# Moving relu features of a second-layer block from VectorE to GpSimd, and a gate bias out of the matmuls

**Profiler page.** One profiled execution on the slowest core, in us unless ns is written; L12 is line 12 of the kernel. 1 busy time (PEld: TensorE's weight loads), 2 busy tenths in 40 slices (PEclk: granted clock), 3 DMA queues, 4 the chain that ended last, 5 costly groups with the idle time before them and its releaser, 6 DMA issues.

```text
span 1539.9 us, 25266 instructions
## 1 busy us (share of the span) xinstructions
PE 1316.7 (86%) x6313; PEld 595.1 (39%) x6313; DVE 1341.6 (87%) x3714; ACT 1177.4 (76%) x1354; POOL 415.4 (27%) x623
## 2 busy tenths in 40 slices
PE   3798687878765999899999899998999998999997
PEld 2466455555541233333333333333333333333333
DVE  4686687878768899999999999999999999999987
ACT  1566576777626988888888888888888888888860
POOL 1702100000000333333333334333333333333310
PEclk9899899999976999999999999999999999999999
DMA  4001200000000000000000000000000000000001
GB/s 176 14 1 35 13 1 0 0 0 0 0 5 14 14 18 28 23 18 17 17 22 23 24 17 17 17 27 24 17 17 17 25 19 24 17 17 17 27 25 31
DMA packets 36761, 31.59 MB, mean 21 GB/s; under 512 B 4102, under 2 KB 33593, under 8 KB 36722
## 3 DMA queue, kind: packets, MB, share of 16 engines
q1 hardware_dynamic: 35698, 29.79, 6.4%
q0 software_dynamic: 1024, 1.35, 0.8%
HBM read 29.12 MB, written 2.75 MB: 21 GB/s over the span
## 4 chain that ended last, share of the span: by engine, by line
PE 39%; DVE 21%; issue 8%; DVEq 2%; ACT 1%; ACTq 0%
PE ps L1282 12%; DVE arena L1021 10%; PE ps L1295 10%; DVE arena L1007 6%; PE ps L1361 4%; PE ps L1348 3%; PE ps L1331 3%; PE ps L1347 2%; PE ps L1339 2%; DVE z L1047 1%; DVE spread L1073 1%; DVE nmax L1013 1%; PE ps L1303 1%; DVEq L1064 1%; DVEq L1020 1%
## 5 line engine op out<-in xcount | busy, mean ns | idle before, releaser
L1021 DVE SCALAR_TENSOR_TENSOR arena<-arena,ps 128x512 f32<-128x512 f32 x1024 | 676.6, 680 | 62.1 <-PE ps L1295 60.8
L1157 ACT ACTIVATE arena<-arena,eps 128x4096 f32<-128x4096 f32 x128 | 474.7, 3713 | 41.9 <-DVE arena L1007 29.5
L1295 PE MATMUL ps<-spread,sel 128*128 128x512 f16 x1024 | 355.8, 384 | 77.1 <-DVE arena L1021 68.2
L1258 POOL TENSOR_SCALAR arena<-kT,negq 128x512 f32<-128x512 f32 x240 | 170.7, 711 | 533.1 <-DVE arena L1021 530.2
L1149 ACT ACTIVATE arena<-kT,q 128x512 f32 (+1 forms) x360 | 239.9, 721 | 67.0 <-DVE arena L1021 67.0
L1282 PE MATMUL ps<-arena,phi_cols 128*32 128x512 f32 x2048 | 276.5, 614 | 7.3 <-ACT arena L1157 7.3
L1295 PEld LDWEIGHTS ps<-spread,sel 128*128 128x128 f16 x1024 | 96.7, 97 | 452.6 <-DVE arena L1021 365.7
L1007 DVE TENSOR_SCALAR arena<-kT,q 128x512 f32 (+1 forms) x424 | 220.0, 530 | 0.3 <-PEq L760 0.3
L1264 POOL TENSOR_SCALAR arena<-arena,q 128x512 f32<-128x512 f32 x240 | 175.7, 732 | 23.2
L486 ACT ACTIVATE kT<-ps,region 128x512 f32<-128x512 f32 x128 | 88.2, 689 | 106.6 <-DVE region L556 100.8
L1348 PE MATMUL ps<-z,wge 128*128 128x512 f32 x256 | 137.4, 618 | 0.0
(11 more groups left out here) (197 smaller groups left out, 1826.6 us busy)
## 6 DMA issues: line engine op xcount, KB each, us to landing
wge<-in_e_wg SPq DMA_DIRECT2D x32, 256.0 KB
w1e<-in_e_w SPq DMA_DIRECT2D x32, 128.0 KB, 2.1
w2e<-in_e_w SPq DMA_DIRECT2D x32, 128.0 KB, 2.1
w3e<-in_e_w SPq DMA_DIRECT2D x32, 128.0 KB, 2.1
region<-in_w SPq DMA_DIRECT2D x1, 2048.0 KB
out<-x SPq DMA_DIRECT2D x4, 256.0 KB, 3.1
region<-in_wqk SPq DMA_DIRECT2D x1, 512.0 KB, 4.5
region<-in_wv SPq DMA_DIRECT2D x1, 512.0 KB, 5.2
```

The costliest lines, as they stand in the source:

```text
L1021: dve.scalar_tensor_tensor(feat[:, j, k, :], feat[:, j, k, :], 1.0, psB[:, k % BANKS, :], ALU.mult, ALU.mult, accum_out=sums[:, j, gg, c:c ...
L1157: act.activation(grp, grp, ACT.Sqrt, bias=eps[:]).then_inc(e_ready, 2)
L1258: pool.tensor_scalar(feat[:, j, QUADS * gg + c, :], kT[:, b * N:(b + 1) * N], HUGE, negq[:, b % 2, at - b * N // 2:at - b * N // 2 + 1], A ...
L1295: pe.matmul(psB[:, k % BANKS, :], sel[:, gg, c, :], spread[:, j, :], start=True, stop=True).then_inc(bc_done, 1)
```

**Old kernel.**

| what | value |
|---|---|
| median time, 3 runs | 1538.42 us |
| profiled execution: time, span | 1541.85 us, 1539.9 us |
| TensorE busy, share of the span | 1316.7 us, 86% |
| VectorE busy | 1341.6 us, 87% |
| ScalarE busy | 1177.4 us, 76% |
| GpSimd busy | 415.4 us, 27% |
| granted clock of TensorE, mean | 0.975 |
| one relu feature on ScalarE (L1149) | 721 ns |
| one square root of two groups (L1157) | 3713 ns |

**Computes.**

```python
# attention of layer 1: every pair (i, j) of 512 tokens has a feature vector of 64
e = relu(rho(q[:, :, None, :] + k[:, None, :, :]))   # = sqrt(relu(q + k) + 1e-8), less a constant
scores = einsum('bija,a->bij', e, Wphi)
ex = exp(scores - max(scores))
part1 = einsum('bij,bjc->bic', ex, Vy)
Ew = einsum('bij,bija->bia', ex, e)
part2 = einsum('bia,ca->bic', Ew, We_w) + We_b * denom
out = (part1 + part2) / denom

# one of 8 experts of layer 1
z = (x @ w1 + b1) * (x @ w2 + b2)
s = silu(z @ wg + bg)
y = s @ w3 + b3
```

**Patch.** GpSimd makes 2 of 4 relu tiles in every group, in place of 1: 16 of a block's 32, and VectorE makes 5 in place of 12, ScalarE 11 in place of 12. The gate's bias is no longer added by a matmul of one row. Half of it goes into the tanh as ScalarE's bias (`bgh`, made once by VectorE), a new GpSimd pass `lift` adds 1 to the tanh, and VectorE's silu instruction adds the whole bias to the gate's PSUM bank and multiplies by the lifted tanh. The biases of all experts are loaded once, element by element transposed, in the first layer, in place of one row per block. The silu, the gate matmuls and a right product change places among the tiles, and ScalarE waits for `bgh` ahead of its first instruction of this stage.

```diff
-    ON_POOL = [1, 1, 1, 1, 1, 1, 1, 1]
-    ON_DVE = [2, 1, 2, 1, 2, 1, 2, 1]
+    ON_POOL = [2, 2, 2, 2, 2, 2, 2, 2]
+    ON_DVE = [1, 0, 1, 1, 0, 1, 1, 0]
     ON_ACT = [QUADS - d - p for d, p in zip(ON_DVE, ON_POOL)]
...
+            for f in range(GT):
+                sp.dma_start(g.bge[:, f, :], g.e_bg[:, f * P:(f + 1) * P].rearrange("e p -> p e"),
+                             allow_slow_non_contiguous=True).then_inc(small_in, 16)
...
-        SPLIT_AT, SILU_AT = (7, 1), ((6, 2), (6, 3))
+        SPLIT_AT, SILU_AT, LIFT_AT = (7, 1), ((7, 0), (7, 2)), 6
...
-                    dve.wait_ge(tanh_ready, m * GT + f + 1)
-                    dve.scalar_tensor_tensor(s[:, f, :], s[:, f, :], 1.0, (psZ, psX)[f], ALU.add,
-                                             ALU.mult).then_inc(s_ready, 1)
+                    dve.wait_ge(lifted, m * GT + f + 1)
+                    dve.scalar_tensor_tensor(s[:, f, :], (psZ, psX)[f], bg[:, f, bass.ds(m % E, 1)], s[:, f, :],
+                                             ALU.add, ALU.mult).then_inc(s_ready, 1)
...
                         dve.tensor_scalar(share, share, 0.5, None, ALU.mult).then_inc(halved, 1)
+                        dve.tensor_scalar(bgh[:], bg[:], 0.5, None, ALU.mult).then_inc(bg_halved, 1)
...
-                        act.activation(s[:, f, :], (psZ, psX)[f], ACT.Tanh, scale=0.5).then_inc(tanh_ready, 1)
+                        act.sem_inc(act_passed, 1)
+                        act.activation(s[:, f, :], (psZ, psX)[f], ACT.Tanh, bias=bgh[:, f, bass.ds(m % E, 1)],
+                                       scale=0.5).then_inc(tanh_ready, 1)
...
+                act.wait_ge(bg_halved, 1)
                 for n in range(2 * GROUPS):
                     roots(n // GROUPS, n // GROUPS, n % GROUPS, ahead=True)
...
+                def lift(m):
+
+                    if m:
+                        pool.wait_ge(placed, 2 * m)
+                    for f in range(GT):
+                        pool.wait_ge(tanh_ready, m * GT + f + 1)
+                        pool.tensor_scalar(s[:, f, :], s[:, f, :], 1.0, 1.0, ALU.mult, ALU.add).then_inc(lifted, 1)
...
                     for gg in range(GROUPS):
+                        if gg == LIFT_AT:
+                            lift(m)
+                        if gg == GROUPS - 1 and m + 2 < MB:
+                            place(m)
                         if m + 2 < MB:
-                            if gg == GROUPS - 1:
-                                place(m)
                             features(m + 2, gg)
...
-                    if half == 0:
-                        pe.matmul((psZ, psX)[f], bg[0:1, f * P:(f + 1) * P], ones[0:1, 0:1].to_broadcast([1, N]), start=True, stop=False)
                     ins = pe.matmul((psZ, psX)[f], wg[:, half * DFF + f * P:half * DFF + (f + 1) * P], z[:, half, :],
-                                    start=False, stop=(half == 1))
+                                    start=(half == 0), stop=(half == 1))
...
-                            (3, 3): lambda: gate(m, 0, 0),
-                            (4, 1): lambda: gate(m, 0, 1),
-                            (4, 3): lambda: gate(m, 1, 0),
-                            (5, 1): lambda: gate(m, 1, 1),
+                            (3, 2): lambda: gate(m, 0, 0),
+                            (4, 0): lambda: gate(m, 0, 1),
+                            (4, 2): lambda: gate(m, 1, 0),
+                            (4, 3): lambda: gate(m, 1, 1),
                             (6, 1): lambda: transpose_ex(m, j, none),
                             (6, 3): lambda: final or left_product(m + 1, 0, first=1 if none else 0),
-                            (7, 1): lambda: final or right_product(m + 1, 0),
+                            (7, 3): lambda: final or right_product(m + 1, 0),
...
-                    sp.dma_start(bg[:], g.e_bg[bass.ds(e, 1), :]).then_inc(wg_in, 16)
```

More of the change, by code:

```diff
@@ L129, in layers_kernel @@
         g.b1e, g.b2e, g.b3 = sb("b1e", [P, GT, E]), sb("b2e", [P, GT, E]), sb("b3", [E, D])
-        g.bge, g.ones = sb("bge", [1, DFF]), sb("ones_row", [1, 1])
+        g.bge, g.bgh = sb("bge", [P, GT, E]), sb("bgh", [P, GT, E])
         g.w1e, g.w2e = sb("w1e", [P, DFF]), sb("w2e", [P, DFF])
@@ L434, in _ @@
                 sp.dma_start(v, src).then_inc(small_in, 16)
-            sp.wait_ge(small_in, 16 * len(small))
+            for f in range(GT):
+                sp.dma_start(g.bge[:, f, :], g.e_bg[:, f * P:(f + 1) * P].rearrange("e p -> p e"),
+                             allow_slow_non_contiguous=True).then_inc(small_in, 16)
+            sp.wait_ge(small_in, 16 * (len(small) + GT))
             sp.wait_ge(eo_out, 16)
@@ L736, in prepare_constants @@
     pool.memset(g.eps[:], EPS_RHO)
-    pool.memset(g.ones[:], 1.0)
     pool.memset(g.rho, -math.sqrt(EPS_RHO))
@@ L925, in second_layer @@
         phi_cols, eps = g.phi_cols, g.eps
-        b1, b2, bg, ones = g.b1e, g.b2e, g.bge, g.ones
+        b1, b2, bg, bgh = g.b1e, g.b2e, g.bge, g.bgh
         ex = sb("ex2", [P, 2, N])
@@ L959, in second_layer @@
         act_passed = sem("act_passed")
+        lifted, bg_halved = sem("lifted"), sem("bg_halved")
         negq_ready, pool_cut, pool_feat = sem("negq_ready"), sem("pool_cut"), sem("pool_feat")
@@ L1237, in place @@
                             pool.wait_ge(placed, 2 * m + h)
+                        pool.wait_ge(lifted, (m + 1) * GT)
                         made = min(m * sum(ON_POOL) + sum(ON_POOL[:-1]), (MB - 2) * sum(ON_POOL))
@@ L1344, in gate @@
                         pe.wait_ge(z_ready, (m + 1) * GT)
-                        pe.wait_ge(wg_in, (m + 1) * 32)
-                    if half == 0:
-                        pe.matmul((psZ, psX)[f], bg[0:1, f * P:(f + 1) * P], ones[0:1, 0:1].to_broadcast([1, N]), start=True, stop=False)
+                        pe.wait_ge(wg_in, (m + 1) * 16)
                     ins = pe.matmul((psZ, psX)[f], wg[:, half * DFF + f * P:half * DFF + (f + 1) * P], z[:, half, :],
-                                    start=False, stop=(half == 1))
+                                    start=(half == 0), stop=(half == 1))
                     if half:
```

**Predicted.** ScalarE was taken as the longest engine, 27.9 us a block, with about 2 us lost: about 29.9 us a block, 2.6 less. Over some 30 blocks, 1538 - 78 + 12 for the late start = 1472 us, between 1440 and 1515.

**Effect.** Run time went up by 8.0%.

The changed kernel takes 1663.28 us (median of 10 runs, 1652.16 to 1673.40); the kernel before took 1540.49 us beside it. The ratio is 1.080, 95% interval 1.077 to 1.083: it is 123 us slower, where 66 us faster was forecast. The profiled execution is one of the longer ones (1674.01 us).

What follows compares the result with a forecast made beforehand.

Steps and rivals of the forecast that it cites:

- the late start: Before the first block: ScalarE's roots wait for the halved bias behind VectorE's row, about 12 us later.
- VectorE and ScalarE would be relieved, GpSimd had room: Inside a block: VectorE loses 3.8 us, ScalarE one tile of 0.72 us; GpSimd gains 13 us, reaching 25.3 us.
- the relief of all three engines: Inside a block: 2.6 us less, to about 29.9 us; 78 us gained over some 30 blocks.
- TensorE would gain 2.3 us a block from the bias passes: Inside a block: TensorE loses four bias passes of 0.56 to 0.64 us, 2.3 us, leaving 27.5 us.
- The places in the order of work were taken as neutral: Inside a block: about 2 us lost against 1.8 before, for the square root and right product; earlier gate matmuls not mentioned.
- late roots: Each group: square root follows two serial GpSimd tiles, 2.9 us after its last reduction; within the about 2 us lost.
- the late right product: Inside a block: the right product waits for a later silu; within the about 2 us lost a block.
- The strongest way to slower: Inside a block: GpSimd falls behind, a block takes 32.6 us, late start added: about 1553 us; slower 0.10.

Runs made afterwards that it cites:

- the new feature lists alone: Kernel before with only the three lists dealing out relu tiles changed (GpSimd 16 a block, VectorE 5, ScalarE 11): 1517.44 us, ratio 0.985.
- the bias part alone: Changed kernel with the three feature lists of before (GpSimd 8 tiles a block, VectorE 12, ScalarE 12): 1653.97 us, ratio to before 1.073.

**Why the prediction was wrong.**

The main cause: the change left TensorE a thin stretch and two waits in each block, its granted clock fell to half (1.2 in place of 2.4 GHz) for 8.4 us of a block on average, and VectorE, which needs TensorE's broadcasts, idled 7.3 us a block in place of 1.8. Adding 22 matmuls a block whose results nobody uses held the clock at 1.00 and took the changed kernel from 1663 to 1592 us: 71 of the 123 us lost came back with the clock, with the added matmuls' own time already counted against it. What is left is a first block 11.0 us late, and waits at full clock: VectorE still idled 4.1 us a block in that run, 1.5 us of it at a block's first two tiles, behind a right product that waits for the later silu.

The loss can be walked through in steps, each a kernel that ran: the kernel before 1540.1 us; with the new feature lists alone 1517.4; with the bias passes also removed from TensorE 1537.8; with all of the change but the gate matmuls' places 1595.5; with the whole change 1663.3. So the features gave 22.6 us, and then 20.4 us went with the passes, 57.6 us with the late silu and right product, the bias's new way with its GpSimd pass, and the late start together, and 67.8 us with four gate matmuls put one to two tiles earlier. The steps depend on their order: the late silu and right product alone cost 76.0 us on top of the feature lists.

Point by point:

- **VectorE and ScalarE would be relieved, GpSimd had room.** Right in its sign, too large in its size. The prediction took 7 relu tiles of 0.54 us off VectorE. The remaining five grew to 0.77 us with the feature lists alone, so VectorE lost 2.6 us of them and not 3.8; and its idle time ahead of the reductions went from 1.8 to 2.8 us a block. A block went from 32.5 to 31.7 us: 0.8 us, where the relief of all three engines had been put at 2.6.
- **TensorE would gain 2.3 us a block from the bias passes.** This is the step that failed first. Busy time was booked as a saving, and the clock was taken as given. The relief came where the passes stood: VectorE had waited 0.97 us a block there for TensorE, and with the passes taken out of the kernel with the new feature lists, and nothing else changed, that wait was gone. But TensorE's clock now fell in every block, the mean from 700 to 1400 us going from 0.99 to 0.93, and VectorE idled 2.4 us in place of 0.3 us at the end of the block. The kernel got 20 us slower.
- **The places in the order of work were taken as neutral.** The prediction gave about 2 us of idle time a block for late roots and the late right product together. It did not price the earlier gate matmuls at all. Before the change the last of them stood in the sixth group, where TensorE has little else; with it in the fifth, TensorE had 0.78 us of work in 2 us there, and the clock fell before TensorE had even begun to wait for the exponentials. Putting the four back alone gave 68 us, and half clock went from 8.4 to 3.5 us a block. The right product was moved with the silu, but only one reduction stands between the second silu and the tiles that need the broadcasts behind the right product: TensorE waited 1.7 us a block for that silu, and VectorE then for the broadcasts, 1.9 us a block at the next block's first two tiles.
- **Late roots.** The mechanism was there: ScalarE waited 5.9 us a block for GpSimd (111.7 us in 19.1 blocks). What it costs depends on what VectorE has to do in that time. With the feature lists alone ScalarE waited 3.5 us a block and the kernel was still faster: VectorE, with the two silu instructions to do just there, idled 0.2 us a block behind that wait, against 3.5 us in the changed kernel. Moving the silu away is only a part of that, since with the late silu and right product added to the feature lists it idled 0.5 us there. The late roots do cost something next to the rest of the change: the feature lists, which alone gave 22.6 us, cost 9 us on top of it (1654 us with the old lists, 1663 with the new). With the roots taken one group later, so that they did not wait, the changed kernel still took 1652 us, but its scores then waited for other roots.
- **The late start.** Right: 12 us forecast, 11.0 us measured at the first reduction.
- **The strongest way to slower.** The prediction named GpSimd falling behind, at 1553 us. GpSimd's tiles stayed at 0.70 and 0.71 us, and with GpSimd's old load of features and the rest of the change the kernel took 1654 us: it was not that load. The lift pass was not run by itself.

The clock is a thing that the profile before could not show, since every window of blocks had 1.00. But it did show the thin stretch: TensorE had 1.36 of 2 us of work in two windows in a row. The Trainium skill, page "TensorE: Matmul & The Clock Gate", section "Part 1: The HAM clock gate", says that the halved clock is the default and that activity releases it. These traces agree: 0.50 after a thin stretch, 1.00 again from 975 us, after TensorE had been busy without a break from 971 us, and 1.00 throughout with unused matmuls added. By that rule a pass that is removed can cost time, and 20 us were measured.

What stays open: the GpSimd pass that lifts the tanh was not run apart from the late silu and right product, so its own share of the 57.6 us is not known; nor was the changed kernel run with its start put right. What exactly makes the clock fall stays open too: these runs show in which stretch it fell and what brought it back.

**What to carry to other kernels.**

Work taken off an engine is a gain only where another engine waits for that work, and the hole that it leaves has a price of its own: for TensorE it can halve the clock of what comes next. Here the bias passes taken out won VectorE 1.0 us of waiting a block and cost it 2.1 us. Before moving matmuls to earlier places, look at the busy time of TensorE in windows of a few microseconds on both sides, not at its share of the span. And a change in two parts is best timed in its parts: here the feature lists alone were 1.5% faster, the bias part alone 7.3% slower.

**What the runs showed of the hardware.**

The same eight score matmuls took 1.06 us at a granted clock of 1.00 and 1.93 us at 0.50, and the clock followed TensorE's activity within a single 32 to 38 us block: it fell once or twice in every block of the changed kernel. Unused matmuls brought back 71 us.

VectorE's relu tile from SBUF to SBUF (tensor_scalar, 128 x 512) took 539 ns on average with 8 GpSimd tiles a block and 773 ns with 16, while its reduction, which reads PSUM, stayed at 679 to 682 ns. In the kernel before, the tiles that overlapped no GpSimd instruction took 478 ns on average and the others 601 ns; with 16 GpSimd tiles a block every one overlapped. The Trainium skill, page "GPSIMD Engine Reference", section "1. Specifications", says that GpSimd shares its SBUF interfaces with VectorE, with contention for VectorE's instructions in a 2-port mode or with two SBUF inputs. These durations agree with contention; that the relu tile is such an instruction, no run here shows.
